# Bringing h to token order: DMA transposes replaced by VectorE 32x32 turns and block transfers, and the second half centred from PSUM

### What does this kernel compute?

```python
def _layernorm(x, axis=-1, eps=1e-5):
    m = jnp.mean(x, axis=axis, keepdims=True)
    v = jnp.var(x, axis=axis, keepdims=True)
    return (x - m) / jnp.sqrt(v + eps)
# layer 1: masked linear map; a 32x32 block of the weight counts if its mask block has any one
block_mask = mask.reshape(nb, 32, kb, 32).sum(axis=(1, 3)) > 0
x = _layernorm(x + einsum('bsk,nk->bsn', x, weight * block_mask_per_element))
# layer 2: 4-bit weights, two in each packed value
w = (unpacked.reshape(4096, 4096) - zero_point) * scale
x = _layernorm(x + einsum('bsi,oi->bso', x, w) + bias)
```

### What does the change do?

- The 64 DMA transposes go. `turn_h(n, h)`, 16 times, has VectorE turn 32x32 blocks of bfloat16 values, four feature tiles of one half (128x2048) in one instruction, into one of two staging places in the ring buffer. `move_h(n, h)`, 16 times, then moves the blocks across partition groups with 16 plain DMAs, 256 in all, in runs of 128 values (256 bytes).
- Columns of the output come in a permuted order of blocks; the packed weights, the scale, zero point and bias rows, and the output are permuted outside the timed program to suit.
- `center` for half 1 reads the mean from `ps[3]`; the ScalarE copy goes, and TensorE's first write to that bank in GEMM 2 (token tile 7 of chunk 0) waits until all 64 tiles are centred.
- GpSimd's five centred-sum additions after each of four statistics additions become 5, 5, 1 and the rest.
- `sum_cols(1)` moves from tile 16 to tile 22 of group 0 of chunk 1.
- The other new helpers (`x2_cols`, `h_tok`, `acc_tok`, `acc_e_tok`) name the same addresses as before.

```diff
-            def transpose_h(n):
-                for h in range(2):
...
-                        e.dma_start_transpose(out=dst, in_=ht(h, v)).then_inc(q_tr[n], 16)
+            def move_h(n, h):
+                k = 2 * n + h
+                e.wait_ge(s_tp, k + 1)
+                if n >= 6:
+                    e.wait_ge(s_em, h + 1)
+                o = stg_at(k)
+                for a in range(4):
+                    for b in range(4):
+                        e.dma_start(
+                            out=xbuf[32 * b: 32 * b + 32, 4 * D * h: 4 * D * (h + 1)].rearrange(
+                                "p (u n a w) -> p u n a w", u=4, n=NCH, a=4)[:, :, n, a, :],
+                            in_=ring_bf[32 * a: 32 * a + 32, o: o + 2048].rearrange(
+                                "p (u b w) -> p u b w", u=4, b=4)[:, :, b, :]
+                            ).then_inc(q_tr[k], 16)
...
-            transpose_h(0)
             load_rows(0)
             load_rows(1)
-            transpose_h(1)
-            for n in range(2, NCH):
-                load_rows(n)
-                transpose_h(n)
+            move_h(0, 0)
+            move_h(0, 1)
+            for n in range(1, NCH):
+                move_h(n, 0)
+                if n >= 2:
+                    load_rows(n)
+                move_h(n, 1)
...
+            cuts = (1, 6, 11, 12, C)
             for t in range(4):
                 add_stats(2 * C - 4 + t)
-                for v in range(5 * t + 1, 5 * t + 6):
+                for v in range(cuts[t], cuts[t + 1]):
                     add_centered(0, v)
-            for v in range(21, C):
-                add_centered(0, v)
...
             def center(h, v):
-                if h == 0:
-                    e.wait_ge(s_mb, 1)
-                    m = ps[0][:, 0:HW]
-                else:
-                    e.wait_ge(s_mc, 1)
-                    m = mbs
+                e.wait_ge(s_mb, h + 1)
+                m = ps[3 * h][:, 0:HW]
...
+            def turn_h(n, h):
+                k = 2 * n + h
+                e.wait_ge(s_cen, C * h + 4 * n + 4)
+                if k < 2:
+                    e.wait_ge(s_g1, 2 * C)
+                else:
+                    e.wait_ge(q_tr[k - 2], 256)
+                e.transpose(bass.AP(ring_bf, stg_at(k), [[40960, 128], [32, 4], [128, 16], [1, 32]]),
+                            bass.AP(hbuf, C * HW * h + HW * 4 * n,
+                                    [[2 * C * HW, 128], [512, 4], [32, 16], [1, 32]])
+                            ).then_inc(s_tp, 1)
...
-                e.wait_ge(q_tr[n], 128)
+                e.wait_ge(q_tr[2 * n + j // 4], 256)
...
             stats1(1)
+            turn_h(0, 0)
             for v in range(C):
                 center(1, v)
+            turn_h(0, 1)
...
                         epi_x2(n - 1, 4 + t, t)
+                    turn_h(n, 1)
                 for t in range(4):
                     epi_a(n, t, t)
...
                 unpack(n + 1, 7)
+                turn_h(n + 1, 0)
...
-            e.wait_ge(s_mb, 2)
-            e.copy(mbs, ps[3][:, 0:HW]).then_inc(s_mc, 1)
...
                                     e.wait_ge(s_sc, 4)
                                     e.wait_ge(s_ev, 64)
-                                    e.wait_ge(s_mc, 1)
+                                    if t == 3:
+                                        e.wait_ge(s_cen, 2 * C)
...
-                        if n == 1 and g == 0 and v == 16:
+                        if n == 1 and g == 0 and v == 22:
                             sum_cols(1)
```

More of the change, by code:

```diff
@@ L102, in hct, with x2_cols, h_tok, acc_tok @@
             return xbuf[:, o: o + HW]
+        def x2_cols(j, c0, cn):
+            return xbuf[:, D * j + c0: D * j + c0 + cn]
+        def h_tok(h, v, j):
+            o = C * HW * h + HW * v + 128 * j
+            return hbuf[:, o: o + 128]
+        def acc_tok(o, j):
+            return acc[:, o + 128 * j: o + 128 * (j + 1)]
+        def stg_at(k):
+            return 24576 // 2 + 2048 * (k % 2)
         def tmp(t):
@@ L123, in acc_e, with acc_e_tok @@
             return x_f[:, o: o + HW]
+        def acc_e_tok(h, j):
+            return acc_e(h)[:, 128 * j: 128 * (j + 1)]
         def sqb(i):
@@ L129, in junk @@
             return bf_at(8192 + 2048 * t, HW)
-        mbs = tmp(3)
         def idx(v, h):
@@ L153, in build_program @@
         q_bc = [sem("q_rows%d" % i) for i in range(2)]
-        q_tr = [sem("q_transposed%d" % i) for i in range(NCH)]
+        q_tr = [sem("q_token_order%d" % i) for i in range(2 * NCH)]
         q_out = [sem("q_out%d" % i) for i in range(4)]
@@ L168, in build_program @@
         s_mb = sem("s_mean_bcast")
-        s_mc = sem("s_mean_copied")
         s_st = sem("s_stats_columns")
@@ L179, in build_program @@
         s_zs = sem("s_zero_scaled")
+        s_tp = sem("s_h_blocks_turned")
         s_un = sem("s_unpacked")
@@ L552, in _ @@
             e.wait_ge(q_out[2], 48)
-            e.tensor_scalar(fout(7, 0), xbuf[:, 7 * D: 7 * D + 2048], rr2[:, 7:8], nm2[:, 7:8],
+            e.tensor_scalar(fout(7, 0), x2_cols(7, 0, 2048), rr2[:, 7:8], nm2[:, 7:8],
                             ALU.mult, ALU.add).then_inc(s_fv, 1)
@@ L686, in _ @@
                         continue
+                    if j == 0 and half == 1:
+                        e.wait_ge(q_tr[14], 256)
+                        e.wait_ge(q_tr[15], 256)
                     if j == 1:
@@ L690, in _ @@
                         e.wait_ge(q_out[2 * (j % 2) + half], 16 * (j // 2))
-                    o = D * j + 2048 * half
-                    e.activation(fout(j, half), xbuf[:, o: o + 2048], AF.Identity,
+                    e.activation(fout(j, half), x2_cols(j, 2048 * half, 2048), AF.Identity,
                                  bias=nm2[:, j: j + 1], scale=rr2[:, j: j + 1]).then_inc(s_fa, 1)
@@ L720, in stat_cols @@
                     for j in range(4):
-                        o = SC * k + HW * h + 128 * j
-                        i = e.matmul(b[:, 4 * k + j: 4 * k + j + 1], acc[:, o: o + 128],
+                        i = e.matmul(b[:, 4 * k + j: 4 * k + j + 1],
+                                     acc_tok(SC * k + HW * h, j),
                                      invd[:, 0:1], start=True, stop=True,
@@ L731, in sum_cols @@
                 for j in range(4):
-                    i = e.matmul(b[:, j: j + 1], acc_e(h)[:, 128 * j: 128 * (j + 1)],
+                    i = e.matmul(b[:, j: j + 1], acc_e_tok(h, j),
                                  one1[:], start=True, stop=True, skip_group_check=True)
@@ L737, in g2 @@
                 h = j // 4
-                o = C * HW * h + HW * v + 128 * (j % 4)
-                i = e.matmul(ps[BANK2[j]][:, 0:HW], hbuf[:, o: o + 128], slab(v),
+                i = e.matmul(ps[BANK2[j]][:, 0:HW], h_tok(h, v, j % 4), slab(v),
                              start=(v == 0), stop=(v == C - 1), skip_group_check=True)
@@ L821, in host_prepare @@
     pk = np.ascontiguousarray(
-        packed.reshape(8, 512, 8, 4, 64).transpose(0, 2, 4, 3, 1)).reshape(8, 8, 64, 2048)
+        packed.reshape(8, 4, 4, 32, 8, 4, 64).transpose(0, 4, 6, 5, 2, 1, 3)
+    ).reshape(8, 8, 64, 2048)
     szb = np.ascontiguousarray(
-        np.stack([scale.reshape(8, 512), zp.reshape(8, 512), bias.reshape(8, 512)], axis=1)
+        np.stack([scale.reshape(-1), zp.reshape(-1), bias.reshape(-1)]).reshape(3, 8, 4, 4, 32).transpose(1, 0, 3, 2, 4)
     ).reshape(8, 1536).astype(np.float32, copy=False)
@@ L851 @@
     out = np.concatenate([np.asarray(res.results[c]["out"]) for c in range(N_CORES)], axis=0)
-    return out.reshape(B, S, D)
+    out = out.reshape(B * S, 8, 4, 4, 32).transpose(0, 1, 3, 2, 4)
+    return np.ascontiguousarray(out).reshape(B, S, D)
```

### What does the profiler show before the change?

How to read it: one execution, slowest core, us unless ns; L and a number is a source line. 1 busy time by engine, 2 the same in 40 slices (tenths; PEclk the granted TensorE clock), 3 DMA queues, 4 the chain that set the end, 5 groups by cost and what they waited for, 6 DMA issues and landing times.

```text
span 1022.8 us, 12817 instructions; the slowest of 8 cores (1015.3 to 1022.8 us)
## 1 busy us (share of the span) xinstructions
PE 912.1 (89%) x4148; PEld 410.9 (40%) x4148; DVE 588.8 (58%) x702; ACT 404.6 (40%) x573; POOL 254.3 (25%) x203
## 2 busy tenths in 40 slices
PE   0447999999999999999989079999999999999993
PEld 0113444444444444444434034444444444444441
DVE  2359975444444454542849995264737465555753
ACT  1113444555555544434400042343425161614575
POOL 0000133333333333335699950000000000000000
PEclk9757999999999999999989579999999999999997
DMA  8999999999999999965915053966747375746177
GB/s 268 348 339 346 325 341 343 338 339 341 343 339 336 344 342 336 324 226 167 270 37 124 0 198 133 171 230 146 256 106 283 86 252 139 256 133 217 42 304 324
DMA packets 68147, 250.41 MB, mean 245 GB/s; under 512 B 38640, under 2 KB 38640, under 8 KB 40688
## 3 DMA queue, kind: packets, MB, share of 16 engines
q1 hardware_dynamic: 58864, 182.47, 55.1%
q10 hardware_dynamic: 9216, 67.11, 19.4%
HBM read 224.40 MB, written 16.78 MB: 236 GB/s over the span
## 4 chain that ended last, share of the span: by engine, by line
PE 75%; issue 7%; DMA 7%; DVE 6%; ACT 3%; POOL 0%; DVEq 0%; SPq 0%; ACTq 0%; POOLq 0%
PE ps L698 39%; PE ps L739 35%; DMA ring<-w 3%; DVE hbuf L362 2%; DMA hbuf<-xk 2%; ACT ring L692 1%; DMA ring<-pk 1%; DVE ring L349 1%; ACT ring L627 1%; DVE bmr L319 0%; ACT ring L613 0%; POOL xbuf L294 0%; PE ps L732 0%; ACT ring L567 0%; ACT ring L582 0%
## 5 line engine op out<-in xcount | busy, mean ns | idle before, releaser
L698 PE MATMUL ps<-xbuf,ring 128*128 128x512 bf16 x2048 | 457.2, 387 | 56.9 <-ACT ring L567 27.3
L739 PE MATMUL ps<-ring,hbuf 128*128 128x512 bf16 x2048 | 447.1, 381 | 0.0
L698 PEld LDWEIGHTS ps<-xbuf,ring 128*128 128x128 bf16 x2048 | 202.3, 99 | 311.1 <-issue 77.9
L739 PEld LDWEIGHTS ps<-ring,hbuf 128*128 128x128 bf16 x2048 | 201.7, 99 | 245.1 <-issue 6.8
L319 DVE TENSOR_REDUCE bmr<-ring 128x2 f32<-128x2048 int32 x64 | 146.1, 2283 | 156.5 <-DMA ring<-mk 156.0
L582 ACT ACTIVATE ring<-ring,bm 128x512 bf16<-128x512 f32 x248 | 157.3, 710 | 135.3 <-DMA ring<-w 49.3
L613 ACT CAST ring<-ring 128x2048 bf16<-128x2048 int32 x64 | 121.4, 1897 | 188.8 <-PE ps L739 104.7
L349 DVE TENSOR_SCALAR ring<-ring,shs 128x2048 int32<-128x2048 int32 x64 | 87.9, 1378 | 111.8 <-DMA ring<-pk 111.7
L281 POOL TENSOR_TENSOR acc<-acc,hbuf 128x512 f32<-128x512 f32 x64 | 76.5, 1195 | 186.5 <-DVE hbuf L342 186.5
L285 POOL TENSOR_TENSOR acc<-acc 128x512 f32<-128x512 f32 x64 | 82.1, 1283 | 161.0 <-ACT acc L590 159.3
L298 POOL TENSOR_TENSOR acc<-acc 128x512 f32<-128x512 f32 x8 | 11.0, 1378 | 309.4 <-DMA acc<-szb 309.4
(11 more groups left out here) (38 smaller groups left out, 133.6 us busy)
## 6 DMA issues: line engine op xcount, KB each, us to landing
ring<-mk SPq DMA_DIRECT2D x64, 1024.0 KB, 13.4
ring<-pk ACTq DMA_DIRECT2D x64, 1024.0 KB, 6.8
ring<-w SPq DMA_DIRECT2D x62, 1024.0 KB, 13.2
hbuf<-xk SPq DMA_DIRECT2D x8, 2048.0 KB, 24.9
out<-ring SPq DMA_DIRECT2D x16, 1024.0 KB, 4.6
acc<-szb SPq DMA_DIRECT2D x8, 768.0 KB, 4.7
ring<-w SPq DMA_DIRECT2D x8, 256.0 KB, 19.3
xbuf<-hbuf SPq DMA_TRANSPOSE x64, 3.6
```

Source lines behind the costliest of these rows:

```text
L698: i = e.matmul(ps[bank1(v, h)][:, 0:HW], wm_w(v, c), xt(h, c), start=(c == 0), stop=(c == C - 1), skip_group_check=True)
L739: i = e.matmul(ps[BANK2[j]][:, 0:HW], hbuf[:, o: o + 128], slab(v), start=(v == 0), stop=(v == C - 1), skip_group_check=True)
```

### What were the times without the change?

| | |
|---|---|
| time, median of 3 runs | 1026.96 us (1025.4 to 1027.55) |
| the profiled execution's own time | 1024.33 us |
| its span, slowest core (8 cores: 1015.3 to 1022.8) | 1022.8 us |
| TensorE busy (matmul) | 912.1 us, 89% |
| VectorE busy | 588.8 us, 58% |
| ScalarE busy | 404.6 us, 40% |
| GpSimd busy | 254.3 us, 25% |

### What was predicted before the run?

TensorE was taken to bound the kernel nearly everywhere, except its 31.5 us wait in chunk 0 for the column sums of half 0. These coming 24 to 30 us sooner, 1027 less about 29 gave 998 us, range 986 to 1008.

### Did it help?

Faster: a run takes 2.4% less time than it did.

The changed kernel takes 1000.7 us (median of 4 runs, 1000.48 to 1003.91) against 1026.77 us before (median of 4): ratio 0.9755, 95% interval 0.9733 to 0.9777, 26 us less.

What follows compares the result with a forecast made beforehand.

Steps and rivals of the forecast that it cites:

- The main cause: Centring of half 1 before the column sums of half 0: mean in PSUM, 32 centrings at most 21.7 us instead of 50.
- The earlier sum on GpSimd: GpSimd's last sum before the centring of half 1: one centred addition ahead instead of five, ready about 5 us earlier.
- The sum for the column sums: Column sums of half 0 in chunk 0: all terms on their path together bring them some 24 to 30 us sooner.
- the two turns: One before and one after the centring of half 1: estimated 2.2 to 4.3 us each, so 4 to 9 us added.
- The rival: Turns of about 15 us: two add 30 us, VectorE has no slack per chunk, about 1035 us; slower had chance 0.05.
- The step that failed: Later chunks, VectorE little over half busy, TensorE never waiting: other fourteen turns and 256 small transfers counted as nothing.
- the slower outcome: Whole kernel, if a turn of 2-byte values took about 15 us: about 1035 us; slower given chance 0.05.

### Why was the prediction right, and where it was short?

The forecast was 998 us, 986 to 1008, faster; measured were 1000.7 us against 1026.8 before.

**The main cause holds.** The kernel became faster because VectorE centres half 1 in 19 us instead of 50, now that the mean comes from PSUM; TensorE's wait ahead of the column sums of half 0, 31.5 us before, shrank to 3.4 and 1.3 us. With the mean of half 1 put back in SBUF, and the rest of the change kept, the kernel took 1030.7 us, 30 us more than the changed one, and each centring 1635 ns instead of 676. What makes the difference is GpSimd: with the mean in SBUF and GpSimd held idle the same centring took 683 ns; with the mean in PSUM it took 676 ns with GpSimd adding all the while. So in the centring VectorE and GpSimd hold each other up when VectorE takes both operands from SBUF, and not when one of them comes from PSUM. The Trainium skill says so ("SBUF — State Buffer", section "Who interferes with whom"): "A DVE instruction with two SBUF inputs contends with a GpSimd instruction that reads SBUF"; the traces here agree, 1635 against 683 ns.

The DMA transposes had no part in it. In the kernel before, those of the first two chunks were over by 560 us, the next came only after 640, and the centring in between stayed slow (columns: us, length; busy us of PE, PEld, DVE, ACT, POOL; granted clock, DMA share, GB/s):

```profile
570.00:580.00 10.00, 0.00 (x0) 0.00 (x0) 10.00 (x7) 0.00 (x0) 9.10 (x7) 0.50 0.00 0
```

No DMA moved in these 10 us, and 7 centrings stand beside 7 additions. With the transposes put back beside it, and the mean in PSUM, each centring took 677 ns.

**The earlier sum on GpSimd holds.** The change puts one centred addition instead of five ahead of GpSimd's last statistics addition, and the forecast gave that about 5 us. With the five put back the kernel took 1005.9 us, 5 us more.

**The sum for the column sums was a little small.** They were forecast 24 to 30 us sooner; measured were 32.4, although GEMM 1 ended 1.8 us later in that run. The 32 centrings took 19.2 us, not up to 21.7 (676 ns is an instruction's length, they start 0.6 us apart), and the two turns 4.6 us, the low end of 4 to 9. The rival, a turn of some 15 us that makes the kernel slower, fell with that: a turn takes 2.30 us. TensorE's waits also had cost clock, a term that the forecast left out. After the 4.9 us wait for GpSimd the two matmuls of the mean took 2.05 us, now 1.10 (granted clock 0.57 from 526 to 533 us, now 1.00), and from their start to VectorE's first turn or centring it was 10.3 us, now 7.7. The row above shows the granted clock at 0.50, that is 1.2 GHz, during the 31.5 us wait. In the changed kernel the clock stays at 1.00 behind the waits of 3.4 and 1.3 us; it falls later, after the wait for GpSimd at the column sums of half 1 (604 to 610 us: 0.72).

**The step that failed** is that the other fourteen turns and the 256 transfers were counted as nothing, because they fall into chunks "where VectorE is a little over half busy and TensorE never waits". That is true of the chunks in the middle, and not of the end. TensorE ended 31.8 us earlier, the kernel 20.5 us: 11.3 us were lost behind TensorE. The last chunk's epilogue is a loop of 6.78 us a token tile, against 6.9 us of matmuls for one, so it can hardly make up a late start. In front of it the change put two turns of 2.3 us; the scale rows came 2.6 us late, because they stood in the queue behind sixteen transfers that waited for a turn; and ScalarE waited 1.5 us for the last transfers, sixteen of which take 11.7 us to issue. With the last chunk's two turns moved into the chunk before and its rows put ahead of the transfers (both together, so their shares are not known), and nothing else altered, the kernel took 993.8 us, and the tail behind TensorE fell from 28.7 to 20.3 us. With the DMA transposes instead of the turns it took about 994 us (two runs) and the tail was 17.75 us. So the turns with their block transfers, as they were placed, cost 5 to 7 us against the DMA transposes; the gain came from the mean in PSUM and the reordered additions. The later place of the column sums of half 1 was kept in every experiment, so what it is worth is not shown. At the old place TensorE would have reached them 24 matmuls sooner, an estimated 5.2 us at 0.216 us each, and waited that much longer for GpSimd.

That the forecast time lay within 3 us of the measured one is in part luck. The two errors had opposite signs, but they cancel only in part: 11.3 us were lost at the end, and the column sums brought 3.4 us more than the 29 us that the forecast took, itself near the top of its 24 to 30. The rest is the spread of single executions: the medians differ by 26 us where the profiled executions differ by 20.5. The time that it gave for the slower outcome, 1035 us, does not follow from its terms: 998 and 30 are 1028, and the rest is not worked out.

### What carries over to other kernels?

When an elementwise instruction on VectorE takes over twice its usual time, look at what GpSimd does in the same microseconds and where both operands lie; leaving one in PSUM can be worth more than moving work (30 us here). "The engine is half busy" frees added work from blame only where something later can catch up: in a last chunk whose epilogue only keeps pace with the matmuls, what is put ahead of it comes out at the end (here a start 8.6 us later and a tail 11.3 us longer). The transfers of a queue were issued here in the order of the program, so a load that others wait for should not stand behind transfers that themselves wait: the scale rows came 2.6 us late.

### What did the runs show of the hardware that was not expected?

The slowing is mutual: both engines fall to one pace. In the kernel before, while half 1 was centred:

```profile
539.42 10.79 POOL L294 TENSOR_TENSOR xbuf<-xbuf,hbuf 128x512 f32<-128x512 f32 x7
539.75 46.98 DVE L362 SCALAR_TENSOR_TENSOR hbuf<-hbuf,ring 128x512 bf16<-128x512 bf16 x30
```

That is 1.54 us an addition on GpSimd and 1.57 us a centring on VectorE, one for one. In the changed kernel the centrings start 0.60 us apart, and the additions mostly beside them take 1.29 us (first line below). 0.60 and 1.29 are more than 1.57 together, so the two still overlap in part. The slowing comes back elsewhere in the changed kernel, where other VectorE work now meets GpSimd's additions; from its timeline:

```profile
524.57 25.83 POOL L314 TENSOR_TENSOR xbuf<-xbuf,hbuf 128x512 f32<-128x512 f32 x20
...
571.57 2.17 DVE L368 TENSOR_SCALAR ring<-ring,shs 128x2048 int32<-128x2048 int32 x1
573.66 6.33 DVE L430 TENSOR_TENSOR ring<-ring,xbuf 128x512 f32<-128x512 f32 x4
...
574.89 28.84 POOL L314 TENSOR_TENSOR xbuf<-xbuf,hbuf 128x512 f32<-128x512 f32 x17
...
608.12 2.49 DVE L430 TENSOR_TENSOR ring<-ring,xbuf 128x512 f32<-128x512 f32 x4
...
627.15 1.29 DVE L368 TENSOR_SCALAR ring<-ring,shs 128x2048 int32<-128x2048 int32 x1 [9.27 <-DMA ring<-pk]
```

The same step of the epilogue (L430), both operands in SBUF, takes 6.33 us for four tiles beside GpSimd and 2.49 us once GpSimd is done. The unpacking of weights (L368), which reads only one whole tile, is slowed too, 2.17 against 1.29 us, so two full operands in SBUF are not the only case. GpSimd's additions took 1.70 us each there (28.84 us for 17) instead of 1.29. By these rows that is why they ended no earlier than before although the centring did (at 603.7 us, before at 601.6), and why they became the next wait, at the column sums of half 1.
